# Tokens of the next batch made inside the attention, routed layer moved to the end of the u products

### What is the reference?

```python
h = tok(x)                      # embedding + causal 4-gram convolution, rotation, RMS norm, * norm_w
h = h + scan_mixer(layernorm(h))  # conv of 3 taps, in_w, silu -> u; B, C, delta; scan over 16 states
h = h + experts(layernorm(h))     # 4 experts, the 2 best of each token
h = h + attention(layernorm(h)) @ W_o   # 16 heads of 16, causal softmax
h = h + routed(layernorm(h))      # one of 8 weight tiles for each position
```

### What was edited?

Token products of batch b+1 become eight side units ("tokens") in the last two quads of batch b's attention. Their squares go between the exponentials of the last quad, and their scaling and statistics into its eighth slot. Normalisation, transposes and the four tap sums of b+1 stand between the attention and the output product; before, two of the tap sums ran on GpSimd. The first batch's tokens are made ahead of the loop. The trig table and the word ids are loaded at the start of the third quad, ahead of the last quad's rows of maxima in the queue. A copy on ScalarE behind the fifth u product brings the new h into place once the old one is scattered. The load of the scattered rows and its statistics are cut into thirds (behind u products 8, 9 and 10), and the routed steps move from products 5 to 14 to products 12 to 15, ten of them behind the last one.

```diff
-ROUTE_STEPS = {5: 2, 6: 2, 7: 2, 8: 2, 9: 2, 10: 2, 11: 1, 12: 1, 13: 1, 14: 1}
+ROUTE_STEPS = {12: 1, 13: 2, 14: 3, 15: 10}
+KEEP_AT = 4
+STATS_AT = (8, 9, 10)
+BEGIN_AT = 11
+TOKENS = [(QUADS - 2, UNITS + LAG - 5 + i) for i in range(5)] + [(QUADS - 1, n) for n in (0, 2, 3)]
+WORDS_AT = 15
+SQUARES = {1: (0, 1), 2: (2, 3), 3: (4,), 4: (5,), 5: (6,), 6: (7,)}
+ROOT_AT = 6
+SCALE_AT = 8
+for i, (g, n) in enumerate(TOKENS):
+    PLANS[g][n].append(("tokens", 0, i))
...
# loads (SP queue)
-                sp.dma_start(sorted_h, sorted_h_dram.rearrange("(j p) n -> p j n", p=P)).then_inc(sorted_in.sem, 16)
+                third = SORTED // 3
+                for r in range(3):
+                    sp.dma_start(sorted_h[:, third * r:third * (r + 1), :],
+                                 sorted_h_dram[third * P * r:third * P * (r + 1)].rearrange("(j p) n -> p j n", p=P))\
+                      .then_inc(sorted_in[r].sem, 16)
...
-                place_rows(b, 3)
-                sp.wait_ge(score_mm.sem, score_mm.at(b, 3 * UNITS))
+                sp.wait_ge(score_mm.sem, score_mm.at(b, 2 * UNITS))
                 sp.dma_start(trig, a["c_trig"]).then_inc(trig_in.sem, 16)
                 sp.wait_ge(ids_clear.sem, ids_clear.at(b, 2))
                 load_ids(b + 1)
+                place_rows(b, 3)
...
# GpSimd
-                for j in (0, 3):
-                    nc.gpsimd.tensor_tensor(differences[:, j, :, :], tap(1 if j else 0), tap(3 if j else 2),
-                                            ALU.subtract).then_inc(taps_pool.sem, 1)
                 gather_out(b)
...
# ScalarE
+                    if n == KEEP_AT:
+                        act.wait_ge(h_sent.sem, h_sent.at(b, 0))
+                        nc.scalar.activation(h[:, :, :].rearrange("p i n -> p (i n)"),
+                                             next_h.rearrange("p i n -> p (i n)"), ACT.Copy).then_inc(h_kept.sem, 1)
...
+                        if g == QUADS - 1:
+                            for i in SQUARES.get(k, ()):
+                                square_tokens(b + 1, i, next_xn[:, i, :], raw_tokens(i))
+                            if k == ROOT_AT:
+                                token_root(b + 1)
...
                 for p in range(NT // 2):
+                    norm_root(b + 1, 0, p)
+                for p in range(NT // 2):
                     copy_turned(b, 3, p)
+                for p in range(NT // 2):
+                    copy_turned(b + 1, 0, p)
...
# TensorE
                 turn(b, 3, None)
-                pe.wait_ge(xT_ready.sem, xT_ready.at(b, 16))
+                turn(b + 1, 0, 0, src=next_xn, follows=True)
                 for i in range(NT):
                     for c in range(DC):
-                        last = mm(tile_bank(i), xT[:, c, span(i)], w_o[:, c, :], start=(c == 0), stop=(c == DC - 1))
+                        last = mm(tile_bank(i), yT[:, c, i * P:(i + 1) * P], w_o[:, c, :], start=(c == 0), stop=(c == DC - 1))
...
# VectorE
+                    for n, side in enumerate(PLANS[g]):
+                        if g == QUADS - 2 and n == WORDS_AT:
+                            match_words(b + 1, onehot)
+                        if g == QUADS - 1 and n == SCALE_AT:
+                            scale_tokens(b + 1, raw_tokens)
                         for unit in side:
                             side_unit(*unit)
                 for unit in LAST:
                     side_unit(*unit)
-                dve.drain()
-                match_words(b + 1)
+                normalise_tokens(b + 1)
+                sum_taps(b + 1)
                 for p in range(NT // 2):
                     dve.wait_ge(wo_mm.sem, wo_mm.at(b, p + 1))
                     tt(all_h[:, p * HALF:(p + 1) * HALF], all_h[:, p * HALF:(p + 1) * HALF], ps[:, p, :],
                        ALU.add).then_inc(h_ready.sem, 1)
```

More of the change, by code:

```diff
@@ L166 @@
 PLANS = [turn_plan(g) for g in range(QUADS)]
+for i, (g, n) in enumerate(TOKENS):
+    PLANS[g][n].append(("tokens", 0, i))
 LAST = [("y", QUADS - 1, 1)]
 SIDE = {unit: k for k, unit in enumerate(FIRST + [u for plan in PLANS for side in plan for u in side] + LAST)}
-assert len(SIDE) == QUADS * (RAW + 1 + NH)
+assert len(SIDE) == QUADS * (RAW + 1 + NH) + NT
 def side_bank(at):
@@ L300, in build @@
         ids = buf_scan[:, 0:2 * S].bitcast(I32).rearrange("p (c s) -> p c s", c=2)
-        onehot = buf_y[:, 0:S].bitcast(BF16).rearrange("p (c s) -> p c s", c=2)
-        trig = buf_delta[:, :].rearrange("p (i n) -> p i n", i=NT)
+        onehot_first = buf_y[:, 0:S].bitcast(BF16).rearrange("p (c s) -> p c s", c=2)
+        onehot = buf_scan[:, 3 * S:4 * S].bitcast(BF16).rearrange("p (c s) -> p c s", c=2)
+        trig_first = buf_delta[:, :].rearrange("p (i n) -> p i n", i=NT)
+        trig = buf_y[:, :].rearrange("p (i n) -> p i n", i=NT)
+        next_h = buf_delta[:, 0:NT * D].rearrange("p (i n) -> p i n", i=NT)
+        next_xn = buf_delta[:, NT * D:2 * NT * D].rearrange("p (i n) -> p i n", i=NT)
+        yT = buf_u[:, 0:DC * S].rearrange("p (c s) -> p c s", c=DC)
         taps_sum = token_rows[:, 0:DC * E].rearrange("p (c n) -> p c n", c=DC)
@@ L306, in build @@
         partial_odd = buf_y[:, 2 * S + 2 * D + 2 * HALF:4 * S]
-        rotated = buf_du[:, 0:1024].rearrange("p (r n) -> p r n", r=2)
+        rotated_first = buf_du[:, 0:1024].rearrange("p (r n) -> p r n", r=2)
+        rotated = buf_scan[:, 0:1024].rearrange("p (r n) -> p r n", r=2)
         squares = buf_du[:, 1024:1024 + NT * D].rearrange("p (i n) -> p i n", i=NT)
@@ L390, in tap, with raw_tokens @@
             return xT[:, :, j // 2 * 2:j // 2 * 2 + S].rearrange("p c (s r) -> p c s r", r=2)[:, :, :, j % 2]
+        def raw_tokens(i):
+            return xT[:, i // 4, 1 + i % 4 * D:1 + (i % 4 + 1) * D]
         def span(i):
@@ L411, in build @@
         w_saved = signal("w_saved")
-        sorted_in = signal("sorted_in", 16)
-        sorted_stats = signal("sorted_stats", 1)
+        sorted_in = [signal(f"sorted_in{r}", 16) for r in range(3)]
+        sorted_stats = signal("sorted_stats", 3)
         sorted_root = signal("sorted_root", 1)
@@ L423, in build @@
         onehot_done = signal("onehot_done", 2)
-        tok_mm = signal("tok_mm", NT)
-        tok_rot = signal("tok_rot", NT)
+        tok_mm = signal("tok_mm")
+        tok_rot = signal("tok_rot")
         tok_sum = signal("tok_sum", NT)
         tok_sq = signal("tok_sq", NT)
-        tok_root = signal("tok_root", NT // 2)
-        tok_rec = signal("tok_rec", NT // 2)
+        tok_root = signal("tok_root", 1)
+        tok_rec = signal("tok_rec", 1)
+        h_kept = signal("h_kept", 1)
         ln_stats = signal("ln_stats", 3 * NT // 2)
@@ L435, in build @@
         xT_ready = signal("xT_ready", 4 * NT // 2)
-        taps_dve = signal("taps_dve", 2)
-        taps_pool = signal("taps_pool", 2)
+        taps_dve = signal("taps_dve", K3 + 1)
         u_mm = signal("u_mm", PRODUCTS)
@@ L589, in _ @@
             sp.wait_ge(prep_mm.sem, TABLE_MM)
-            sp.dma_start(trig, a["c_trig"]).then_inc(trig_in.sem, 16)
+            sp.dma_start(trig_first, a["c_trig"]).then_inc(trig_in.sem, 16)
             sp.wait_ge(w_gathered.sem, 16 * SORTED)
@@ L624, in _ @@
                 load_sorted(b)
-                sp.wait_ge(tok_rot.sem, tok_rot.at(b, NT))
+                sp.wait_ge(h_kept.sem, h_kept.at(b, 1))
                 load_late_w()
@@ L689, in _ @@
                 load_ids(b + 1)
+                place_rows(b, 3)
             load_sorted(B)
-            sp.wait_ge(trig_in.sem, trig_in.at(B, 16))
+            sp.wait_ge(xT_ready.sem, xT_ready.at(B, NT // 2))
             load_late_w()
@@ L741, in _ @@
             with pool.Fori(0, B) as b:
-                pool.wait_ge(xT_ready.sem, xT_ready.at(b, NT // 2))
-                alone(pool)
-                for j in (0, 3):
-                    nc.gpsimd.tensor_tensor(differences[:, j, :, :], tap(1 if j else 0), tap(3 if j else 2),
-                                            ALU.subtract).then_inc(taps_pool.sem, 1)
                 gather_out(b)
@@ L842, in copy_turned @@
                 act.wait_ge(ln_turned.sem, ln_turned.at(b, k * 4 + p + 1))
-                nc.scalar.activation(xT[:, :, 1 + 2 * P * p:1 + 2 * P * (p + 1)],
+                dst = yT[:, :, 2 * P * p:2 * P * (p + 1)] if k == 3 else xT[:, :, 1 + 2 * P * p:1 + 2 * P * (p + 1)]
+                nc.scalar.activation(dst,
                                      ps[:, 6 + p % 2, :].rearrange("p (c s) -> p c s", c=DC),
@@ L865, in sorted_deviation @@
             def sorted_deviation(b):
-                act.wait_ge(sorted_stats.sem, sorted_stats.at(b, 1))
+                act.wait_ge(sorted_stats.sem, sorted_stats.at(b, 3))
                 root(sorted_dev[:, :], sorted_mv[:, :, 1], 1.0, ln_eps, sorted_root)
@@ L880, in _, with token_root @@
             act.wait_ge(w_saved.sem, 16 * 4)
-            with act.Fori(0, B) as b:
[L882 to L890, removed]
```

(126 more changed lines are left out.)

### What does the profiler show before the change?

The page is one execution under the profiler, slowest core; times in us unless marked ns, Lnnn a source line. Parts: engine busy times, 40 slices in busy tenths (PEclk is TensorE's granted clock), DMA queues, the critical chain, the costliest instruction groups (busy, mean ns, idle before and its releaser), DMA issues.

```text
span 5400.6 us, 70054 instructions
## 1 busy us (share of the span) xinstructions
PE 4444.9 (82%) x20803; PEld 1999.7 (37%) x20803; DVE 3931.6 (73%) x6680; ACT 2149.2 (40%) x2850; POOL 2320.2 (43%) x1533
## 2 busy tenths in 40 slices
PE   6878888888878888888887888778888788887886
PEld 3226342263413534144341543316333163331633
DVE  6797758877498765977569775697657976579773
ACT  1442345424353253532535325352254523444233
POOL 2683117731286311953129422394114931259311
PEclk7878888798977898788987879878798788987888
DMA  5340324412243312433124231251322413134032
GB/s 205 132 165 34 66 71 147 157 39 49 83 161 130 72 39 79 160 111 75 37 96 171 85 75 49 102 175 62 80 68 105 172 54 71 61 128 168 34 72 90
DMA packets 188180, 531.09 MB, mean 98 GB/s; under 512 B 22830, under 2 KB 67218, under 8 KB 180306
## 3 DMA queue, kind: packets, MB, share of 16 engines
q1 hardware_dynamic: 179370, 502.16, 29.6%
q0 software_dynamic: 8368, 23.73, 1.3%
HBM read 457.91 MB, written 67.11 MB: 97 GB/s over the span
## 4 chain that ended last, share of the span: by engine, by line
PE 39%; DVE 26%; issue 19%; ACT 5%; POOL 4%; DVEq 3%; DMA 3%; SPq 1%; POOLq 0%; ACTq 0%
DVE buf_scan L1788 7%; DVE part_max L1925 5%; PE ps L1455 4%; PE ps L1400 4%; PE ps L1178 3%; PE ps L1437 3%; PE ps L1368 3%; PE ps L1304 2%; PE ps L1130 2%; PE ps L1326 2%; POOL buf_scan L774 2%; PE ps L1198 2%; DVE buf_du L1812 2%; PE ps L1243 2%; PE ps L1218 2%
## 5 line engine op out<-in xcount | busy, mean ns | idle before, releaser
L774 POOL TENSOR_TENSOR buf_scan<-buf_scan,buf_decay 128x1024 f32<-128x1024 f32 x512 | 1196.7, 2362 | 180.6 <-DVE buf_scan L1788 180.6
L1925 DVE TENSOR_REDUCE part_max<-ps 128x1 f32<-128x512 f32 (+3 forms) x1216 | 731.3, 656 | 250.0 <-PE ps L1403 177.7
L1042 ACT ACTIVATE buf_decay<-ps 128x1024 f32<-128x1024 f32 (+2 forms) x640 | 590.2, 939 | 641.8 <-PE ps L1437 639.3
L958 ACT ACTIVATE ps<-buf_delta,neg_a 128x1024 f32<-128x1024 f32 x512 | 572.5, 1118 | 681.2 <-DVE buf_scan L1788 677.0
L1218 PE MATMUL ps<-buf_scan,ident 64*64 64x512 f32 x4096 | 766.1, 832 | 34.6 <-POOL buf_scan L774 33.9
L1208 PE MATMUL ps<-w_v,pick_state 96*128 96x512 bf16 x1024 | 419.6, 502 | 319.2 <-DVE xT L1769 172.1
L817 POOL TENSOR_SCALAR_AFFINE_SELECT buf_decay<-buf_decay 128x256 f32<-128x256 f32 (+1 forms) x384 | 184.3, 485 | 1147.3 <-ACT buf_decay L1042 1146.0
L1788 DVE TENSOR_TENSOR_SCAN buf_scan<-ps,xT 128x1024 f32<-128x1024 f32 x256 | 580.6, 2278 | 24.4 <-ACT ps L958 23.8
L1788 DVE TENSOR_TENSOR_SCAN buf_scan<-ps,xn 128x1024 f32<-128x1024 f32 x256 | 581.2, 2278 | 16.6 <-ACT ps L958 16.2
L1208 PEld LDWEIGHTS ps<-w_v,pick_state 96*128 96x128 bf16 x1024 | 69.1, 105 | 916.5 <-DVE xT L1769 370.0
L783 POOL TENSOR_TENSOR buf_du<-buf_du,g 128x512 f32<-128x512 f32 x128 | 162.3, 1268 | 517.3 <-DVE buf_du L1812 517.3
(11 more groups left out here) (249 smaller groups left out, 7504.6 us busy)
## 6 DMA issues: line engine op xcount, KB each, us to landing
buf_decay<-c_rows_dram SPq DMA_DIRECT2D x512, 512.0 KB, 3.8
qk_parts<-buf_delta SPq DMA_DIRECT2D x32, 768.0 KB, 5.3
buf_u<-qk_parts SPq DMA_DIRECT2D x192, 128.0 KB, 5.8
buf_delta<-in_c_trig SPq DMA_DIRECT2D x9, 2048.0 KB, 8.7
buf_decay<-sorted_h_dram SPq DMA_DIRECT2D x9, 1920.0 KB, 7.8
sorted_out_dram<-buf_scan SPq DMA_DIRECT2D x27, 640.0 KB, 3.3
w_stream<-in_w_moe SPq DMA_DIRECT2D x8, 2048.0 KB, 9.0
w_stream<-w_sorted SPq DMA_DIRECT2D x8, 2048.0 KB, 8.1
```

The source lines that it names most:

```text
L774: nc.gpsimd.tensor_tensor(scan[:, k % RING, :], scan[:, k % RING, :], c_rows[:, k % RING, :], ALU.mult).then_inc(read_out.sem, 1)
L958: nc.scalar.activation(decay[decay_slot(k)], delta[:, c, :], ACT.Exp, scale=neg_a[:, n, c:c + 1]).then_inc(decay_ready.sem, 1)
L1042: nc.scalar.activation(probs_view(n % PROBS, cols, heads), heads_view(2 + 2 * (n % SLOTS), cols, heads), ACT.Exp, scale=float(DH) ** -0.5) ...
L1925: nc.vector.tensor_reduce(part_max[:, i, s0 // HALF, heads[0]:heads[-1] + 1], raw_view(bank, cols, heads), AX_X, ALU.max)\
```

### What were the times without the change?

| what | value |
| --- | --- |
| time, median of 3 | 5391.27 us |
| profiled execution: its own time, its span | 5402.32 us, 5400.6 us |
| mean granted clock of TensorE, share of full speed | 0.845 |
| busy over the span: TensorE, VectorE, ScalarE, GpSimd | 82%, 73%, 40%, 43% |
| y of the last quad and one seam (batch 2 to 3), start of its y transposes to first B/C product | 1383.53 to 1473.51 us |
| four transposes of a normalised pair (L1143), at the seam | 1.11 us |
| copy of a transposed pair (L843) | 0.60 us |
| output product (L1469) | 7.17 us |
| one tap sum on VectorE (L1714) | 1.23 us |
| one square and its read of the accumulator (L884) | 0.42 and 0.19 us |

### What was predicted before the run?

The routed layer's chain through scatter and reload of h was to end each seam: 26 us saved less 9 us of attention, 119 us over seven seams, less 9 + 7.5 us in the last batch, gives 5290 us (5240 to 5345, 8 in 10).

### Did it help?

The kernel now needs 1.7% less time.

The changed kernel takes 5300.98 us (median of four runs, 5299.14 to 5305.8) against 5390.86 us before (median of four runs, 5386.67 to 5398.48): a ratio of 0.9831, 95% interval 0.9816 to 0.9845, 90 us or 1.7% less. The profiled execution took 5305.8 us with a span of 5304.1 us. The profiled execution of the kernel before lies 11 us above its median and this one 5 us, so the traces differ by 96.5 us instead of 90.

The account below looks back on a forecast made before the run.

Parts of the forecast that it names:

- seven seams at 17 us: Between batches: each seam saves 26 us, less 9 us charged to the attention; seven seams give 119 us.
- The seam, 26 us forecast: Second scatter of h to first B/C product: 54.7 us instead of 80.9 us, saving 26 us.
- 47.2 us from the second scatter to the B/C product: Seam: scatter, reload, statistics and routed steps, less about 4 us hidden, plus three u products (5.6 us).
- a scatter that starts 7.5 us later: Seam: next batch's transposes and four tap sums come ahead of the adds to h, some 7.5 us.
- the load in thirds: Scattered rows of h: loading in thirds hides about 4 us of statistics, estimated from 5.0 us.
- the routed layer then sets the end: Seam: u products start right behind the output product; h's scatter, reload, statistics and routed steps set the end.
- The attention, 9 us forecast: Attention: 9 us charged of the 15.5 us of token products and squares, as TensorE and ScalarE have little room.
- 10.6 us of their products: Attention, TensorE: eight token groups at 1.32 us each are 10.6 us.
- The squares on ScalarE, counted as 4.9 us: Attention, ScalarE: eight squares of the tokens take 4.9 us.
- The last batch, 16.5 us forecast: Last batch: it gains nothing and only pays, 9 us of attention plus 7.5 us of later scatter.
- The way to the other side: Whole kernel: attention bears 15.5 us and loads delay the last quad 10 us or more; about 5420 us; slower 0.06.
- all 15.5 us of products and squares land on the attention: Attention in eight batches: all 15.5 us are felt instead of 9 us; part of the slower case.

### Why was the prediction right in its time and direction, and where its steps missed?

The kernel was forecast at 5290 us (5240 to 5345) and took 5301 us. It is faster by 1.7%, where the forecast time was 1.9% below the kernel before. By its own terms, seven seams at 17 us less 16.5 us for the last batch, the forecast gain is 102.5 us and not the 101 us that it wrote.

**The main cause.** Making the next batch's tokens inside the attention lets the u products follow the output product at once (6.9 us behind its start instead of 35.4 us), and putting the routed steps behind the u products gives the scattered rows the time to come back while the products run. Neither half gains anything: with the routed steps moved alone the kernel took 5391.38 us, unchanged against 5389.45 us of the kernel before beside it (ratio 0.9999); with the tokens moved alone it took 5436.44 us, slower than before (ratio 1.0083); with both 5300.98 us. With the tokens moved alone TensorE stood idle for 14.05 us in the seam, waiting for the routed rows with ten u products still to come; in the changed kernel that wait is 3.29 us. So the gain is the overlap of the thirteen early u products with the scatter, the load and the statistics, 28.7 us from the output product to the B/C product (86.9 to 58.2 us), and what the attention pays is taken off it. The loading in thirds and the two tap sums that moved from GpSimd to VectorE came with the tokens in these runs; neither was tried apart.

**The seam, 26 us forecast.** From the first y transpose the seam between batches 2 and 3 fell from 90.0 to 65.3 us, 24.7 us; from the last score product on, the mean gain of the seven seams is 26.6 us. The forecast had 47.2 us from the second scatter to the B/C product and a scatter that starts 7.5 us later; in the seam between batches 2 and 3 the trace shows 50.1 us and 6.1 us. The term that missed there is the load in thirds, which was to hide about 4 us of statistics. From the second scatter to the first routed transpose the kernel before needs 25.4 us at the end of the program, where that chain runs alone. The changed kernel needs 22.2 us there but 24.3 us in the seam, so that 1.1 us of the 4 us are left: VectorE's sums of u products (four of 0.69 us) stand between the thirds there. The step "the routed layer then sets the end" holds only with the smallest margin. The statistics of the first third waited for the load for no more than 1.43 us; when the adds to h were put ahead of the tap sums, so that the scatter started 3.5 us earlier, the kernel took 5319.07 us, 18 us more. The products then started 2.1 us later, and the statistics stand behind the ninth of them on VectorE. The two chains are balanced in the changed kernel, which the prediction did not see.

**The attention, 9 us forecast: the term that was too small.** The exponentials of the attention spread over 140.6 us instead of 126.6 us, 14.0 us more in every batch. By the start of each exponential, 9.0 us of it come where the eight token groups stand (5.8 by the start of the last quad, 3.2 in its first units): most of the 10.6 us of their products. With five of six products left out, 2.3 us of these 9.0 us remain, and the kernel took 5250.84 us, 50 us less. The squares on ScalarE, counted as 4.9 us, cost little: of those 2.3 us the eight products left are 1.8 us (0.22 us each), which leaves 0.5 us for the squares and all else that was added there. In their place came a cost that was not in the sum. The root of the token sums needs another table than the exponentials: two loads of 1.28 us and the root of 0.30 us delay the next exponential by 3.0 us. TensorE idles 3.75 us meanwhile, its clock falls to the 1.2 GHz level (0.57 granted over the next four microseconds and 0.50 in the middle two, 1.00 without the root), and 1.9 us more are lost: 9.0, 3.0 and 1.9 us make up the 14.0 us. With the square root replaced by a square, which needs no other table, the last exponential came 4.6 us earlier and the kernel took 5258.89 us, 42 us less.

"ScalarE: Activation LUTs" of the Trainium skill, section "What ACT_TABLE_LOAD costs", puts a switch of tables at about 1283 ns for the load and some 1380 ns of drain, 2.66 us in all. The trace agrees with the load (1.28 us) but shows no drain behind it here: the root starts 0.02 us after the first load's end and the exponential 0.01 us after the second's. By that section of the Trainium skill two switches would be 5.3 us, an estimate from its figure; the delay that the trace shows for both and the root is 3.0 us, and the measurement decides. "TensorE: Matmul & The Clock Gate" of the Trainium skill, section "Part 1: The HAM clock gate", describes a clock halved behind idle stretches; the trace agrees, with 1.94 against 1.06 us for the same eight products.

**The last batch, 16.5 us forecast.** It only pays: 13.8 us from its B/C product to the end (643.1 to 656.8 us). From the start of the output product to the end nothing was lost (72.6 and 72.3 us): the forecast charged the later scatter there in full, without what the load in thirds gives back, 3.2 us at this place.

**What made the total come out close.** The attention cost 4.6 us more than forecast in each batch (13.6 us from the first to the last score product, where 9 were charged), but the stages between the B/C product and the first score product became 3.1 us shorter in the mean (434.2 to 431.0 us), which no term held. That goes with TensorE's mean granted clock in one stretch, the last products of the experts and the row of products behind them, from 320 to 387 us behind the B/C product. Up to 345 us it was 0.96 to 1.00 before and from there on 0.80 to 0.82; in the changed kernel it was 1.00 and then 0.88 in every batch. With the routed steps moved alone, two of the seven whole batches also had 1.00 and 0.88 there and took 432.1 and 432.2 us; the other five had 0.93 and then 0.80 to 0.84 and took 435.4 to 435.6 us. Why the clock comes out one way or the other was not tried. For the forecast this gain is luck, and it hides most of what the attention term missed: 26.6 us from the last score product to the B/C product, less 13.6 us of the score products, plus 3.1 us, is 16.1 us for a batch, where 17 were forecast.

**The way to the other side.** The loads of the trig table and the word ids ahead of the last rows of maxima were feared to hold up the last quad by 10 us. That did not happen: with one product of six per token group the last quad starts only 0.9 us later than in the kernel before, although those loads stand in the queue as in the changed kernel. The other part of that fear, that all 15.5 us of products and squares land on the attention, came close in size (14.0 us), but with the exchange of tables in place of the squares.

### What carries over to other kernels?

Moving work off a seam pays only if what stands behind it can start; here the next wait, for rows that go out to HBM and back, had to be filled with work that does not need them, and either move without the other was worth nothing or less. When work is put into a stage whose TensorE has little room (busy for 20.13 of 24 us here), charge most of TensorE's part (9.0 of 10.6 us here), and look for functions that make ScalarE exchange its tables between the exponentials: the cost is the loads and then the clock that TensorE loses while it waits. Where two chains end a stage nearly together (1.43 us apart here), shortening one at the expense of the other can lengthen the stage.

### What did the runs show of the hardware that was not expected?

An idle stretch of TensorE of 3.75 us in the last quad was followed by matmuls at half rate (eight value products in 1.94 us, 1.06 us where the idle stretch before was 1.05 us), so a stall of ScalarE of 3.0 us cost the attention 4.6 us, as the run with a square in place of the root shows.

In the kernel before, the second tap sum on VectorE took 2.92 us in every batch, with two tap sums running on GpSimd (5.69 us for both); with all four on VectorE it took 1.22 us, and the four were done in 4.6 us. The cause was not tried apart.
